# Pair products of a 39-field interaction layer: how 20 distances are laid out over seven passes, and where a rounding stands on ScalarE

### What is the reference?

```python
e = stack([tbl_f[ids[:, f]] for f in range(39)], axis=1)     # 512 x 39 x 16
x1 = einsum('bdp,po->bod', pairs(e, e), W0)                  # all 39*39 products, 128 maps
x2 = einsum('bdp,po->bod', pairs(e, x1), W1)                 # 39*128 products, 128 maps
h = concat([sum_d(x1), sum_d(x2), dense_ctx], axis=1)        # 512 x 272
h = relu(h @ W_top1 + b_top1); h = relu(h @ W_top2 + b_top2)
y = h @ W_top3
```

### Which lines change?

Distances are laid out in three blocks of seven (0 to 6, 7 to 13, 14 to 19), so that seven passes hold all of them; the pass at offset 6 has two blocks (78 rows) and comes first in a half. The seventh, narrow pass, its buffers, their clearing and its eight transfers a half are gone, as are the extra rows on passes 2 and 3. The ring still has six places, now shared by all seven passes. In a tick ScalarE's rounding stands ahead of both `x1` copies where it stood between them; TensorE's own order is the same.

```diff
-BLOCKS, BLOCK = 3, 6
-RUN_ROWS = BLOCKS * FIELDS
-ROWS = 128
-EXTRA = ROWS - RUN_ROWS
-COPIES = ROWS + 8
-MORE = {2: BLOCKS * BLOCK, 3: BLOCKS * BLOCK + 1}
-FULL = BLOCK
-PASSES = FULL + 1
...
+BLOCKS, BLOCK = 3, 7
+ROWS = BLOCKS * FIELDS
+LAST_ROWS = 2 * FIELDS
+ORDER = (6, 0, 1, 2, 3, 4, 5)
+PASSES = len(ORDER)
...
         if now:
             steps.append(("multiply",) + now)
-        if con:
-            steps.append(("contract",) + con + (0,))
         if now and not whole(now[0]):
             steps.append(("round",) + now)
         if con:
-            steps.append(("contract",) + con + (1,))
+            steps += [("contract",) + con + (part,) for part in range(PARTS)]
...
 # SyncE
-                    for i in range(FULL):
+                    for i in range(PASSES):
...
-                            sp.wait_ge(products_ready, products_done(number(t, s, i) - PASSES))
-                        for j in range(BLOCKS):
-                            first = FIELDS - BLOCK * j - i
-                            sp.dma_start(right[place][j * FIELDS:(j + 1) * FIELDS, :], ...)
-                        if i in MORE:
-                            first = FIELDS - MORE[i]
-                            sp.dma_start(right[place][RUN_ROWS:ROWS, :], ...)
-                    u = rest_number(t, s)
-                    sp.wait_ge(rest_cleared, 4)
-                    if u >= 2:
-                        sp.wait_ge(products_ready, products_done(number(t, s, FULL) - 2 * PASSES))
-                    for part in range(PARTS):
-                        for j, distance in enumerate(MORE.values()):
-                            for side, first in enumerate((EXTRA, FIELDS + EXTRA - distance)):
-                                sp.dma_start(rest[u % 2][side][rows, :], ...)
+                            sp.wait_ge(products_ready, products_done(r - RING + TWISTED))
+                        for j in range(pass_blocks(i)):
+                            first = FIELDS - BLOCK * j - ORDER[i]
+                            sp.dma_start(right[r % RING][j * FIELDS:(j + 1) * FIELDS, :], ...)
...
 # VectorE
-            for sides in rest:
-                for side in sides:
-                    nc.vector.memset(side[:, :], 0.0).then_inc(rest_cleared, 1)
...
-                if i == FULL:
-                    nc.vector.tensor_tensor(to[rows, 0:BANK], rest[u % 2][0][rows, :], rest[u % 2][1][rows, :], ALU.mult)
-                    return
...
-                cols = slice(0, BANK if s[3] == FULL else WIDE)
 # remainder, and the rounding on ScalarE, now always over 1024 columns
...
 # TensorE
-                    for p in range(PARTS) if i == FULL else (part,):
-                        from_rows, cols = (rest_rows(p), slice(0, BANK)) if i == FULL else (rows, quad_columns(p))
-                        last = mm(sums[:, quad_columns(p)], weights[from_rows, i, :], moving[from_rows, cols], ...)
+                    last = mm(sums[:, cols], weights[rows, k, :], moving, ...)
```

More of the change, by code:

```diff
@@ L17 @@
 TILES = BATCH // TILE
-BLOCKS, BLOCK = 3, 6
-RUN_ROWS = BLOCKS * FIELDS
-ROWS = 128
-EXTRA = ROWS - RUN_ROWS
-COPIES = ROWS + 8
-MORE = {2: BLOCKS * BLOCK, 3: BLOCKS * BLOCK + 1}
-FULL = BLOCK
-PASSES = FULL + 1
-REST_RUN = FIELDS - EXTRA
-REST_ROWS, REST_GROUP = len(MORE) * REST_RUN, 64
-REST_DMAS = 2 * len(MORE) * 2
+BLOCKS, BLOCK = 3, 7
[3 more added lines that the diff above has]
+PASSES = len(ORDER)
 TWISTED = 2
@@ L262, in build @@
         emb = [sb(f"emb{i}", [TILE, FIELDS, DIM]) for i in range(2)]
-        tripled = sb("tripled", [TILE, DIM, COPIES])
-        twist_sb = sb("twist_sb", [RUN_ROWS, TWISTED, RUN_ROWS])
+        tripled = sb("tripled", [TILE, DIM, ROWS])
+        twist_sb = sb("twist_sb", [ROWS, TWISTED, ROWS])
         left = [sb(f"left{i}", [ROWS, HALVES * WIDE]) for i in range(2)]
         right = [sb(f"right{i}", [ROWS, WIDE]) for i in range(RING)]
-        rest = [[sb(f"rest{i}_{side}", [ROWS, BANK]) for side in range(2)] for i in range(2)]
         prod = [sb(f"prod{i}", [ROWS, WIDE]) for i in range(PRODS)]
@@ L377, in build @@
         right_in = [sem(f"right_in{i}") for i in range(RING)]
-        rest_cleared, rest_in = sem("rest_cleared"), [sem(f"rest_in{i}") for i in range(2)]
         products_ready = sem("products_ready")
@@ L400, in pass_rows @@
         def pass_rows(i):
-            return slice(0, REST_GROUP + REST_ROWS if i == FULL else ROWS if i in MORE else RUN_ROWS)
-        def rest_rows(part):
-            return slice(part * REST_GROUP, part * REST_GROUP + REST_ROWS)
+            return slice(0, LAST_ROWS if ORDER[i] == BLOCK - 1 else ROWS)
         def products_at(n, part):
[L408 to L411, removed]
+            parted = min(n, HALVES * PASSES)
+            return n + parted * (PARTS - 1) + (part + 1 if n < HALVES * PASSES else 1)
         def products_done(n):
@@ L416, in ring_number, with pass_blocks, ring_in @@
         def ring_number(t, s, i):
[L418 to L428, removed]
+            return number(t, s, i) - TWISTED
+        def pass_blocks(i):
+            return BLOCKS - 1 if ORDER[i] == BLOCK - 1 else BLOCKS
+        def ring_in(n):
+            return sum(16 * pass_blocks((u + TWISTED) % PASSES) for u in range(n % RING, n + 1, RING))
         def half(s):
@@ L481, in tripled_part @@
             from_emb = emb[t % 2][:, :, :].rearrange("b f d -> b d f")[:, ds, fs]
[L482 to L485, removed]
+            to = tripled[:, :, :].rearrange("b d (c f) -> b d c f", c=BLOCKS)[:, ds, :, fs]
+            return to, from_emb.unsqueeze(2).to_broadcast([TILE, ds.stop - ds.start, BLOCKS, fs.stop - fs.start])
         def gram_out(s, g, h):
@@ L532, in _ @@
                             continue
-                        place = r % RING
                         if r >= RING:
-                            sp.wait_ge(products_ready, products_done(number(t, s, i) - PASSES))
-                        for j in range(BLOCKS):
-                            first = FIELDS - BLOCK * j - i
-                            sp.dma_start(right[place][j * FIELDS:(j + 1) * FIELDS, :], columns[first:first + FIELDS, :]).then_inc(right_in[place], 16)
-                        if i in MORE:
-                            first = FIELDS - MORE[i]
-                            sp.dma_start(right[place][RUN_ROWS:ROWS, :], columns[first:first + EXTRA, :]).then_inc(right_in[place], 16)
-                    u = rest_number(t, s)
-                    sp.wait_ge(rest_cleared, 4)
-                    if u >= 2:
-                        sp.wait_ge(products_ready, products_done(number(t, s, FULL) - 2 * PASSES))
-                    for part in range(PARTS):
-                        for j, distance in enumerate(MORE.values()):
-                            rows = slice(part * REST_GROUP + j * REST_RUN, part * REST_GROUP + (j + 1) * REST_RUN)
-                            for side, first in enumerate((EXTRA, FIELDS + EXTRA - distance)):
-                                sp.dma_start(rest[u % 2][side][rows, :],
-                                             columns[first:first + REST_RUN, quad_columns(part)]).then_inc(rest_in[u % 2], 16)
+                            sp.wait_ge(products_ready, products_done(r - RING + TWISTED))
+                        for j in range(pass_blocks(i)):
+                            first = FIELDS - BLOCK * j - ORDER[i]
+                            sp.dma_start(right[r % RING][j * FIELDS:(j + 1) * FIELDS, :], columns[first:first + FIELDS, :]).then_inc(right_in[r % RING], 16)
             sp.wait_ge(tops_out, (TILES - 2) * TOP_FILLS)
@@ L661, in multiply_pairs @@
                 to = prod[n % PRODS]
-                if i == FULL:
-                    u = rest_number(t, h)
-                    dve.wait_ge(rest_in[u % 2], 16 * REST_DMAS * (u // 2 + 1))
-                    nc.vector.tensor_tensor(to[rows, 0:BANK], rest[u % 2][0][rows, :], rest[u % 2][1][rows, :], ALU.mult).then_inc(products_ready, 1)
-                    return
                 if n < TWISTED:
@@ L670, in multiply_pairs @@
                     r = ring_number(t, h, i)
-                    dve.wait_ge(right_in[r % RING], ring_in(r, i))
+                    dve.wait_ge(right_in[r % RING], ring_in(r))
                     factor = right[r % RING]
@@ L687, in take_remainder @@
                     dve.wait_ge(contracted, 2 * (n - LOS + 1))
-                cols = slice(0, BANK if s[3] == FULL else WIDE)
-                nc.vector.tensor_tensor(prod_lo[n % LOS][rows, cols], prod[n % PRODS][rows, cols],
-                                        prod_hi[n % HIS][rows, cols].bitcast(F32), ALU.subtract).then_inc(lo_ready, 1)
+                nc.vector.tensor_tensor(prod_lo[n % LOS][rows, :], prod[n % PRODS][rows, :],
+                                        prod_hi[n % HIS][rows, :].bitcast(F32), ALU.subtract).then_inc(lo_ready, 1)
             def keep_left(s):
@@ L798, in round_product @@
                     act.wait_ge(contracted, 2 * (n - HIS + 1))
```

(44 more changed lines are left out.)

### What did one profiled run look like?

The page is one execution under the profiler, slowest core; times in us unless marked ns, Lnnn a source line. Parts: engine busy times, 40 slices in busy tenths (PEclk is TensorE's granted clock), DMA queues, the critical chain, the costliest instruction groups (busy, mean ns, idle before and its releaser), DMA issues.

```text
span 251.8 us, 4822 instructions
## 1 busy us (share of the span) xinstructions
PE 224.1 (89%) x1764; PEld 174.6 (69%) x1764; DVE 161.1 (64%) x205; ACT 118.6 (47%) x213; POOL 106.1 (42%) x103
## 2 busy tenths in 40 slices
PE   2979999885789599999999789999988898998996
PEld 2768964334365277798887568887846796886995
DVE  5399753936874687589657764996678277743101
ACT  1768132141323553765567453665676443654202
POOL 4777777877877788788788000000000000000000
PEclk9999999995789956999999999999999999999999
DMA  5999126546545664566366635553663466300000
GB/s 147 319 282 315 29 61 169 150 127 181 162 118 150 162 166 102 159 174 168 96 185 153 159 96 176 163 136 109 178 175 97 133 167 165 93 13 1 3 0 0
DMA packets 18479, 34.26 MB, mean 136 GB/s; under 512 B 5923, under 2 KB 8705, under 8 KB 18456
## 3 DMA queue, kind: packets, MB, share of 16 engines
q1 hardware_dynamic: 15288, 33.13, 46.5%
q0 software_dynamic: 3168, 0.82, 2.9%
HBM read 7.50 MB, written 0.00 MB: 30 GB/s over the span
## 4 chain that ended last, share of the span: by engine, by line
SPq 47%; PE 31%; DVE 7%; DMA 7%; issue 5%; ACT 2%; DVEq 0%
SPq L538 29%; SPq L550 15%; PE top_bank L1121 7%; PE sums L1002 7%; DMA right<-left 5%; PE turn_bank L953 3%; SPq L541 2%; PE wides L1104 2%; DVE gram L606 2%; DVE emb L618 1%; DVE prod L674 1%; PE top_bank L1178 1%; PE wides L967 1%; PE wides L1178 1%; DVE prod_lo L689 1%
## 5 line engine op out<-in xcount | busy, mean ns | idle before, releaser
L567 POOL DMA_INDIRECT emb<-tbl,ids_sb x99 | 105.9, 1070 | 32.6 <-issue 29.9
L674 DVE TENSOR_TENSOR prod<-left,right 117x1024 f32<-117x1024 f32 (+1 forms) x36 | 44.1, 1224 | 29.3 <-DMA right<-left 27.6
L800 ACT CAST prod_hi<-prod 117x1024 fp32r<-117x1024 f32 (+2 forms) x42 | 41.8, 994 | 24.2 <-DVE prod L674 21.4
L689 DVE TENSOR_TENSOR prod_lo<-prod,prod_hi 117x1024 fp32r<-117x1024 f32 (+2 forms) x42 | 47.9, 1141 | 2.1 <-ACT prod_hi L800 2.1
L1121 PE MATMUL top_bank<-gram,w_sb 128*128 128x128 f32 x312 | 38.0, 277 | 0.0
L1002 PE MATMUL sums<-prod_hi,pair_hi 117*128 117x512 f32 (+2 forms) x84 | 36.1, 463 | 2.0 <-DVE prod_lo L689 1.3
L1121 PEld LDWEIGHTS top_bank<-gram,w_sb 128*128 128x128 f32 x312 | 36.1, 192 | 1.7 <-issue 1.4
L1002 PE MATMUL sums<-prod_lo,pair_hi 117*128 117x512 f32 (+2 forms) x84 | 32.2, 409 | 0.0
L1002 PE MATMUL sums<-prod_hi,pair_lo 117*128 117x512 f32 (+2 forms) x84 | 32.2, 409 | 0.0
L837 ACT COPY gram<-wides 128x320 f32<-128x320 f32 x60 | 21.3, 439 | 17.7 <-PE wides L1104 14.8
L1002 PE MATMUL sums<-prod,x 117*128 117x512 f32 (+2 forms) x56 | 27.7, 655 | 0.3 <-DVE prod L665 0.3
(11 more groups left out here) (116 smaller groups left out, 261.9 us busy)
## 6 DMA issues: line engine op xcount, KB each, us to landing
right<-left SPq DMA_DIRECT2D x138, 156.0 KB
rest<-left SPq DMA_DIRECT2D x64, 56.0 KB
emb<-tbl,ids_sb POOLq DMA_INDIRECT x99
gram<-small SPq DMA_DIRECT2D x3, 256.0 KB, 4.3
wt<-W_top SPq DMA_DIRECT2D x1, 768.0 KB
right<-left SPq DMA_DIRECT2D x16, 44.0 KB
wt<-W_top SPq DMA_DIRECT2D x1, 512.0 KB
gram<-small SPq DMA_DIRECT2D x2, 240.0 KB, 2.8
```

The costliest lines, as they stand in the source:

```text
L567: nc.gpsimd.indirect_dma_start(emb[t % 2][:, f, :], None, tables[f], bass.IndirectOffsetOnAxis(ap=ids_sb[:, t, f:f + 1], axis=0)).then_inc ...
L674: nc.vector.tensor_tensor(to[rows, :], left[t % 2][rows, half(h)], factor[rows, :], ALU.mult).then_inc(products_ready, 1)
L689: nc.vector.tensor_tensor(prod_lo[n % LOS][rows, cols], prod[n % PRODS][rows, cols], prod_hi[n % HIS][rows, cols].bitcast(F32), ALU.subtra ...
L800: copy(prod_hi[n % HIS][rows, cols], prod[n % PRODS][rows, cols]).then_inc(hi_ready, 1)
```

### How long did it take before?

| | |
|---|---|
| median of three | 254.41 us |
| profiled execution, own time | 253.64 us |
| its span | 251.8 us |
| TensorE busy | 224.1 us (89%) |
| VectorE busy | 161.1 us (64%) |
| ScalarE busy | 118.6 us (47%) |
| chain that ended last | SyncE's sequencer (SPq) 47%, TensorE 31%, VectorE 7%, transfers 7% |
| of it, by line | SPq L538 (ring) 29%, SPq L550 (rest) 15% |
| VectorE waits for `right<-left` | 27.6 us in L674, 8.2 us in L680 |
| VectorE waits for `rest<-left` | 14.4 us in L665 |
| gathers on GpSimd, L567 | 99, mean 1070 ns, 32.6 us idle between them |

### Faster or slower?

The kernel now needs 4.3% less time.

| | before | after |
|---|---|---|
| median of four | 254.69 us | 243.78 us |
| profiled execution, span | 251.8 us | 242.0 us |
| mean granted clock of TensorE | 0.959 | 0.979 |
| TensorE / VectorE busy | 224.1 / 161.1 us | 223.2 / 164.7 us |
| VectorE waits for ring and rest transfers | 27.6 + 8.2 + 14.4 us | 2.4 + 5.6 us |

The ratio is 0.9568, 95% interval 0.9532 to 0.9604: 4.3% faster. (One of the four runs after, at 253.3 us with a lower clock, is disturbed and not part of the ratio.)

The account below looks back on a forecast made before the run. The prediction took SyncE's issuing to bound the kernel before and TensorE after. From 254.4 us it took 6 for tiles 1 to 3 and 7 for tile 0, added 1: 242.4 us, 8 times in 10 between 232 and 250.

Parts of the forecast that it names:

- SyncE's issuing is the limit, and the change takes it off the path: From about 34 to 195 us SyncE's issuing sets the pace; issues a half fall from 28 (24 us) to 20 (17 us).
- TensorE is the next limit: With SyncE off the path, TensorE, with as many matmuls as before, becomes the limit; VectorE needs about 19.5 us a half.
- Tile 0 gives 7 us: In tile 0, 15 transfers instead of 22 precede the second half, 6 us earlier; the clock may give back 1 us.
- 1.2 us a half in tiles 1 to 3: TensorE's idle time in tiles 1 to 3 counted as a gain of 1.2 us a half for five halves, 6 us.
- The gathers cap only tile 0: The gather for tile 1, about 1.3 us a field, caps what tile 0 can win; no other gather limit in the sum.
- The delayed `x1` copy costs 1 us: The x1 copy stands behind a rounding of 1.06 us; charged 0.2 us at each of six half boundaries, 1 us.

### Why was the prediction right in its total and wrong in its steps?

The main cause of the measured outcome is the number of transfers that SyncE issues: 20 in place of 28 in each of the eight halves of 1024 columns, at about 0.8 to 0.9 us each. With eight transfers of 1.8 KB a half put back behind the ring's, and nothing else, the changed kernel took 255.31 us, the time before (ratio 0.9987). The forecast was 242 us, the time 243.8 us. That they lie so near is luck in part: two terms were wrong by several us and offset each other.

- **SyncE's issuing is the limit, and the change takes it off the path: right.** Its share of the chain that ended last went from 47% to none, and VectorE's waits for these transfers from 50.2 to 8.0 us.
- **TensorE is the next limit: the traces fit it, for most halves.** From 95 to 140 us it waits for no other engine, and ScalarE's longest waits there are for TensorE. Its busy share alone would not show it: that is 44.9 of 45 us, but it was 44.5 in the kernel before. With twelve gathers left out it is busy 134.5 of the 135 us from 95 to 230 us, against 126.9 before. But it was not the only limit, see below.
- **Tile 0 gives 7 us: somewhat too much.** The first product of tile 1 came 5.8 us earlier (75.8 in place of 81.6 us), and the copy of `sums` to `x1` that closes tile 0's second half 4.6 us earlier. (These copies mark the end of each half in what follows; the lead is how much earlier the changed kernel reaches one.) The clock did what the forecast leaned on: with TensorE fed from 50 to 60 us (9.05 of 10 us in place of 6.25), the next ten us were granted a clock of 0.83 in place of 0.67.
- **1.2 us a half in tiles 1 to 3: the first step that failed, too small.** Over the next three halves the lead grew from 4.6 to 14.1 us, so 3.2 us a half. The forecast read TensorE's idle time off one stretch of 15 us (2.9 us) and put nearly none elsewhere; the trace before has as much at 80 us (3.0) and at 185 us (2.7). Part of the rest is the clock, which idle time leaves out: from 80 to 95 us TensorE had been granted 0.77, and now had 1.00.
- **The gathers cap only tile 0: the step that failed, and a term missing from the sum.** The forecast took 1.3 us a gather for granted all through. In the changed kernel the gathers on GpSimd ended at 158 us in place of 139 (mean 1263 in place of 1070 ns), while tile 3 wanted them some 16 us earlier than before. VectorE stood 10.6 us for them, TensorE 5.5 us, at a clock of 0.77 over those 15 us, and the half took 33.8 us in place of 25.6: 8.2 us of the lead of 14.1 were given back. With twelve of those 39 gathers left out the half took 26.3 us and the kernel 235.97 us, so the wait is worth 7.5 us. The gathers' 51% of the chain that ended last is not its price: it says that the chain runs back through them, and taking them off it gave 3%.
- **The delayed `x1` copy costs 1 us: nothing was seen.** TensorE's contractions waited 0.4 us for `x1` in all (0.6 before) and its transposes of `x1` 0.7 us (3.7 before), and with the old order put back the kernel took 243.19 us.

So the total came out near because errors offset each other. Three halves won 9.5 us where 1.2 us a half makes 3.6. The half behind them lost 8.2 us where it should have won 1.2, for a wait that the forecast did not have. Tile 0 gave 2.4 us less than forecast, and the last two halves 4.0 us, 1.6 more.

Why the gathers slowed is shown by three things. A free gather takes 0.94 us; the stretched ones end 0.81 to 0.83 us behind the end of a VectorE instruction, and the longest, 7.08 us, spans six of them run without a gap. With VectorE's remainder alone made to read one operand in place of two, at the same length, the gathers' mean fell from 1263 to 1186 ns and the kernel to 237.50 us. The transfers were the same there, so they are not the cause. And with eight small transfers a half put back, VectorE waited 38.5 us for transfers again and the gathers' mean was 1078 ns. So what slowed them is the change's own success: VectorE without transfer waits leaves few gaps in which a gather can run. Why some rows of VectorE instructions hold a gather to their end, and others let it go between two of them, stays open.

The Trainium skill, page "SBUF — State Buffer", section "Who interferes with whom", says that VectorE and GpSimd share one pair of ports, held for the whole instruction, and that of instructions with at most one SBUF input outside the two-port modes none contends. By that rule the run with the one-operand reduction agrees in the main: no stretched gather ended behind a reduction, and one that ran wholly beside a reduction took 0.95 us. One gather of 3.09 us, which began during a reduction and ended behind the product after it, is not explained by it. The same section says that a VectorE instruction with two SBUF inputs contends with a GpSimd instruction that reads SBUF, but infers that such an instruction does not delay descriptor generation. Here the gathers, which read their row numbers from SBUF (the on-chip memory), were held by exactly these, up to 7.08 us, so for indirect gathers the measurement decides against the inference. Whether it is the read of the row numbers that is held was not tried.

### What carries over to other kernels?

Where an engine that only issues transfers makes up half the chain, count issues, not bytes: doing without eight of 28 was worth 4.3% here, though each is small. Before trusting the sum, ask of every stream that runs ahead unnoticed (here the gathers, 26 us early) how early it will still be once the rest moves 14 us forward, and whether the engine that gets busier shares something with it. A forecast that lands on the total can still have two wrong terms; compare the two traces by milestones, half by half, before calling it understood.

### What did the runs show of the hardware that was not expected?

- An issue on SyncE's queue costs the same for 1.8 KB as for 56 KB between buffers on the chip: eight in 6.30 to 7.38 us and eight in 6.38 to 7.21 us. Both kinds have 28 rows; transfers of 11 rows took 0.74 to 0.84 us each. It is not one figure for every transfer: most of the first loads took 0.35 to 0.47 us each, one of 409.5 KB among them. What makes that difference was not tried.
- An indirect gather on GpSimd was held through six VectorE instructions in a row (7.08 us in place of 0.94), and let go only behind the last. This is not so in every row: where the next such instruction followed without a gap, the changed kernel's gathers from 76 us on were let go 12 times and held on 12 times. Products and remainders, which read two operands in SBUF, held it, and so did copies from SBUF to SBUF (the changed kernel's gather at 93.02 us, 1.41 us long, ended 0.83 us behind such a copy). A reduction of one operand of the same 1.21 us did not hold the one that ran inside it (0.95 us), nor did a copy from the matmuls' output memory of 1.23 us (the gather at 102.12 us, 0.94 us).
- A gather that began together with such a two-operand instruction, at 83.61 us in the changed kernel, was not held and took 0.94 us. One that began 0.08 us behind the start of such an instruction, at 94.73 us, was.
- TensorE starved for 5.5 us and more in one place was granted 0.77 of its full clock over the 15 us around it; with twelve gathers left out the same stretch ran at 1.00.
